# 36 products of a zero tile at the head of TensorE's program, in a recurrent attention and mixture-of-experts layer

## The chip, the cores and the metric

The kernel runs on the 8 NeuronCores of one Trainium2 chip, four to a die. Each core computes its own part of the output and none waits for another. The metric is the device time of the slowest core in microseconds (us); the program is timed in several runs and their median is taken.

## The reference, cut to what matters

```
x = hidden_states                                   # (2, 512, 256)
xn = layernorm(x)
q, k, v = [silu(short_conv(xn @ W, conv_w))  for each of q, k, v]   # 16 heads of 128
g = -exp(A_log) * softplus(xn @ Wfa @ Wfb + dt_bias)                # decay, per head and channel
beta = sigmoid(xn @ Wb)
q, k = l2norm(q) * 128**-0.5, l2norm(k)
per step t:  S = S * exp(g_t);  u = (v_t - k_t S) * beta_t;  S = S + k_t u^T;  o_t = q_t S
s = (rmsnorm(o, o_norm_w) * sigmoid(xn @ Wga @ Wgb)) @ Wo
f = sum over the top 8 of 64 experts of softmax weight * expert(xn)  +  sigmoid(..) * shared expert(xn)
out = x + s * silu(f)
```

All values are float32.

## The kernel before, in words

There are two sequences of 512 rows. A core gives 128 rows of the output, a quarter of one sequence; it takes the rows up to its own (padded to 512 in front with zeros) and runs the recurrence over all of them in 4 chunks of 128, head after head. Eight cores do the same work on different rows.

The program of each engine is written by hand, one list per engine, with semaphores between them. Ahead of the heads stands a **prologue**. SP issues the loads: `xw` (x), the constants, the weights `wab`, the first projection weights `wpc`, the small router and shared-expert weights in `pro`, the masks, the first expert weights `gu`. VectorE takes row means and variances of `xw`, ScalarE the squares and the root, and VectorE writes the normalised rows `xn` in four pieces (L935). TensorE then does, in this order: 8 transposes of `xn` against the identity, in two halves of 4, into the banks `LV` (L592), each half waiting for two more pieces of `xn`; the copies into `xT` are VectorE's (L937) and ScalarE's (L1236). After both copies come `fa` = wab times `xT` with 512 columns (L599), `ga` with 128 (L602), the router's logits with 65 (L606), the shared expert's two products (L610). Then the loop over the heads begins with `project_v` (L377), `project_k` (L369), `project_z` (L363). A matmul of the program in float32 shows as two MATMUL records in the trace, a transpose as one.

From the logits VectorE and ScalarE work out the routing weights. In the turn `i == 4` of TensorE's loop, `finish_prologue` computes beta (L617), clears the bank `ACC` with `mm(ACC[:, :], zeros[:, :], xT[:, 0, :], start=True, stop=False)` (L622), which the running sums of the output add to from then on, transposes the routing weights (L625) and runs the shared expert's last product (L626). ScalarE copies the transposed weights (L1253), SP writes them to memory (`route_rows`), waits for that, and loads them back broadcast to all partitions (`wbc`, twice 1024 KB). Only behind these loads in SP's list stand the loads of the second head's expert weights `gu`.

`zeros` is a 128x128 tile, written by GpSimd as its first instruction of the kernel body (L1346), which raises the semaphore `pro_g` to 1. The bank `ACC` is not touched before L622.

In the loop each head runs: projections, short convolutions, the level products of the in-chunk matrix (L421 to L439), its inverse by 32-wide blocks (L457 to L501), the chunk recurrence (L527 to L557), the experts (L573, L581) and the output product (L566), with five heads in flight. TensorE's list is fixed; an engine that is late delays all that stands behind it.

Of the kernel before, what the change touches and what calls it, by code (L numbers as in the profile page):

```python
# [14 lines left out]
P = 128  # L15
# [13 lines left out]
EXT = SEQ + TAIL  # L29
NX = EXT // CH  # L30
TAPS = 4
QW = TAIL + TAPS - 1
EXPERTS, INNER = 64, 64
PAIRS = EXPERTS // 2
PPU = PAIRS // HEADS
WPC = 8 * P + 3 * TAPS
NORM_EPS, LN_EPS = 1e-6, 1e-5
# [11 lines left out]
def build(nc, x_in, wproj, wout, wab, wrouter, wshared, wsh_down, wgu, wdown, consts_in, masks, route_dram, out):  # L49
    with ExitStack() as ctx:  # L50
        def sb(name, *shape, dt=F32):
            return ctx.enter_context(nc.sbuf_tensor(name, [shape[0], *shape[1:]], dt))

        def ps(name):
            return ctx.enter_context(nc.psum_tensor(name, [P, 512], F32))

        def sem(name):
            return ctx.enter_context(nc.semaphore(name))
# [15 lines left out]
        zeros = sb("zeros", P, P)  # L74
# [85 lines left out]
        IA, CHB, ACC = ps("IA"), ps("CHB"), ps("ACC")  # L160
# [16 lines left out]
        def series(name, parts):  # L177
            counted = sem(name)
            for n, part in enumerate(parts):
                done[f"{name}{part}"] = counted  # L180
                place[f"{name}{part}"] = (len(parts), n)
# [3 lines left out]
        for name in "kvq":  # L185
            series("conv_" + name, range(1, TAPS))
        for name in ("level", "keep_b", "keep_p"):
# [13 lines left out]
        def after(eng, step, u):  # L201

            u = min(u, HEADS - 1)
            if u >= 0:
                per, n = place[step]
                eng.wait_ge(done[step], u * per + n + 1)
# [4 lines left out]
        pro_v, pro_a, pro_p, pro_g = [sem(n) for n in ("pro_v", "pro_a", "pro_p", "pro_g")]  # L211
# [50 lines left out]
        def weight(u, n):  # L262
            return wpc[:, u % 2, n * P:(n + 1) * P]

        def tap_of(u, n, j):
            at = 8 * P + n * TAPS + j
            return wpc[:, u % 2, at:at + 1]
# [87 lines left out]
        def _(pe):  # L355
            mm = pe.matmul
# [23 lines left out]
            def project_q(u):  # L380
# [4 lines left out]
                for k in range(KT):  # L385
                    mm(FB[2][:, 0:QW], weight(u, k), xT[:, k, SEQ - QW:SEQ], start=k == 0, stop=k == KT - 1)
                mm(FB[2][:, 2 * P:2 * P + D], ga[:, :], weight(u, 7), start=True, stop=True)\
# [196 lines left out]

            pe.wait_ge(d_const, 16)
            for h in range(2):
                pe.wait_ge(pro_v, PV_XN + 2 * h)
# [100 lines left out]
        def _(ve):  # L690
            stt, ts, tt = ve.scalar_tensor_tensor, ve.tensor_scalar, ve.tensor_tensor

            def conv_k(u, j):
                if j == 1:
                    after(ve, "tap_k", u)
                else:
                    after(ve, f"conv_k{j - 1}", u)
                stt(kq(u)[:, j:SEQ], FB[1][:, 0:SEQ - j], tap_of(u, 1, TAPS - 1 - j), kq(u)[:, j:SEQ],  # L698
                    ALU.mult, ALU.add).then_inc(done[f"conv_k{j}"], 1)

            def conv_v(u, j):
                if j == 1:
                    after(ve, "tap_v", u)
                else:
                    after(ve, f"conv_v{j - 1}", u)
                stt(act_v(u)[:, j:SEQ], FB[2][:, 0:SEQ - j], tap_of(u, 2, TAPS - 1 - j), act_v(u)[:, j:SEQ],  # L706
                    ALU.mult, ALU.add).then_inc(done[f"conv_v{j}"], 1)

            def conv_q(u, j):
                if j == 1:  # L710
                    after(ve, "tap_q", u)
                else:
                    after(ve, f"conv_q{j - 1}", u)
                q = kq(u)[:, SEQ:EXT]
                stt(q, FB[2][:, TAPS - 1 - j:QW - j], tap_of(u, 0, TAPS - 1 - j), q, ALU.mult, ALU.add)\
                    .then_inc(done[f"conv_q{j}"], 1)
# [332 lines left out]
        def _(ac):  # L1049
# [53 lines left out]
            def tap_q(u):  # L1103
                after(ac, "project_q", u)
                after(ac, "level0", u - 3)
                A(kq(u)[:, SEQ:EXT], FB[2][:, TAPS - 1:QW], ACT.Copy, scale=tap_of(u, 0, TAPS - 1)).then_inc(done["tap_q"], 1)

# [341 lines left out]
```

## Time and profile before

| what | us |
|---|---|
| median of 3 runs | 457.99 |
| lowest and highest run | 457.64, 459.04 |
| time of the profiled execution | 457.73 |
| span of its slowest core (core 3), first to last instruction | 455.8 |
| spans of the other seven cores | 446.8 to 450.1 |
| TensorE busy on core 3 | 402.0 (88%) |
| VectorE, ScalarE, GpSimd busy | 317.8, 298.2, 140.3 |

The time of the profiled execution is 1.9 us above the span of its slowest core; that part lies around the instructions. Where nothing else is said, rows are of core 3. A timeline row gives the start of the first instruction of a group and the stretch to the end of the last, in us; in square brackets is how long the engine was idle before it, and what released it. A matmul's own end is modelled and lies a good quarter to half of a microsecond behind the start of the next, so the pace of a stream is read from start to start.

### The profile page before, as it was taken

How to read it: one execution, taken by the hardware profiler on the slowest of the kernel's cores; microseconds unless marked ns; L12 is line 12 of the kernel's file. 1: busy time of each engine (PE TensorE's matmuls, PEld its weight loads, DVE VectorE, ACT ScalarE, POOL GpSimd, SP SyncE). 2: the span in 40 equal slices, each digit the busy share in tenths (PEclk: the TensorE clock that was granted, in tenths of full speed). 3: DMA queues.
4: the chain of work that ended last, by engine and by line, in shares of the span. 5: the costliest groups of instructions: out<-in, count | busy, mean ns of one | idle time of the engine just before them, and what ended most of it. 6: DMA issues, size and time to landing. Idle time of an engine off the chain costs nothing.

```text
span 455.8 us, 23947 instructions; the slowest of 8 cores (446.8 to 455.8 us)
## 1 busy us (share of the span) xinstructions
PE 402.0 (88%) x9875; PEld 302.7 (66%) x9875; DVE 317.8 (70%) x1097; ACT 298.2 (65%) x676; POOL 140.3 (31%) x267
## 2 busy tenths in 40 slices
PE   0868559999999999999999999999999999898964
PEld 0534247767777777777777777777777777786742
DVE  2351535787888787879797979797878797765412
ACT  3174426596969686868786878787777787651312
POOL 2001213242424242434343333333334334243000
PEclk9996855999999999999999999999999999766655
DMA  7200960303030304030404030403030302000000
GB/s 202 82 0 4 152 174 5 117 6 118 5 131 4 131 5 131 4 130 6 131 4 131 4 131 3 133 3 133 3 132 4 131 4 86 4 14 3 5 10 12
DMA packets 15003, 28.34 MB, mean 62 GB/s; under 512 B 1200, under 2 KB 8624, under 8 KB 14896
## 3 DMA queue, kind: packets, MB, share of 16 engines
q1 hardware_dynamic: 14896, 26.81, 19.9%
q8 instruction: 80, 1.31, 1.1%
q14 instruction: 27, 0.22, 0.2%
HBM read 26.64 MB, written 0.16 MB: 59 GB/s over the span
## 4 chain that ended last, share of the span: by engine, by line
PE 78%; issue 6%; ACT 6%; DMA 5%; DVE 4%; SPq 1%; DVEq 0%; ACTq 0%
PE FB L573 7%; PE LV L435 6%; PE IA L491 6%; PE FB L369 5%; PE FB L377 5%; PE IA L467 5%; PE CHB L527 4%; PE CHB L538 4%; PE CHB L548 4%; PE ACC L581 3%; DMA gu<-wgu 3%; PE LV L421 3%; PE FB L363 2%; PE ACC L566 2%; PE CHB L556 2%
## 5 line engine op out<-in xcount | busy, mean ns | idle before, releaser
L1325 POOL TENSOR_TENSOR kq<-kq,tot 128x256 f32<-128x256 f32 x96 | 65.8, 685 | 232.2 <-PE LV L435 166.5
L1058 ACT ACT_TABLE_LOAD x68 | 87.2, 1283 | 1.9 <-PEq L1441 0.7
L773 DVE TENSOR_TENSOR KpQ<-KpQ,tot 128x320 f32<-128x320 f32 x96 | 50.2, 522 | 16.4 <-PE LV L435 16.3
L1189 ACT ACTIVATE U<-CHB,scal 128x128 f32<-128x128 f32 x64 | 23.3, 365 | 41.7 <-PE CHB L538 41.7
L435 PEld LDWEIGHTS LV<-KpQ,kq 128*32 128x32 f32 x2560 | 29.4, 114 | 26.5 <-issue 17.7
L435 PE MATMUL LV<-KpQ,kq 128*32 128x16 f32 (+1 forms) x2560 | 38.4, 191 | 5.7 <-DVE KpQ L725 3.5
L706 DVE SCALAR_TENSOR_TENSOR act_v<-FB,wpc,act_v 128x511 f32<-128x511 f32 (+2 forms) x48 | 35.7, 743 | 9.0 <-ACT act_v L1101 8.5
L573 PE MATMUL FB<-xT,gu 128*128 128x128 f32 x256 | 36.7, 290 | 2.1 <-DMA gu<-wgu 2.1
L491 PE MATMUL IA<-TP,Ws 32*32 32x16 f32 x2048 | 31.6, 184 | 6.4 <-issue 5.0
L467 PEld LDWEIGHTS IA<-Tr,Bs 32*32 32x32 f32 x2048 | 23.6, 111 | 20.5 <-issue 15.5
L377 PE MATMUL FB<-xT,wpc 128*128 128x512 f32 x64 | 36.2, 651 | 1.1 <-ACT gate L1074 1.1
L573 PEld LDWEIGHTS FB<-xT,gu 128*128 128x128 f32 x256 | 33.7, 205 | 2.9 <-DMA gu<-wgu 2.4
L698 DVE SCALAR_TENSOR_TENSOR kq<-FB,wpc,kq 128x511 f32<-128x511 f32 (+2 forms) x48 | 35.4, 738 | 0.1
L1310 POOL TENSOR_TENSOR tot<-tot 128x160 f32<-128x160 f32 (+2 forms) x96 | 35.1, 365 | 0.0
L491 PEld LDWEIGHTS IA<-TP,Ws 32*32 32x32 f32 x2048 | 24.4, 111 | 14.9 <-issue 9.5
L369 PE MATMUL FB<-xT,wpc 128*128 128x512 f32 x64 | 33.8, 610 | 0.0
L467 PE MATMUL IA<-Tr,Bs 32*32 32x16 f32 x2048 | 30.1, 184 | 1.5 <-issue 1.5
L1148 ACT ACTIVATE Ws<-IA 128x64 f32<-128x64 f32 x64 | 14.1, 220 | 21.8 <-PE IA L467 21.3
L874 DVE SCALAR_TENSOR_TENSOR R<-vT,scal,CHB 128x128 f32<-128x128 f32 x48 | 16.7, 348 | 15.9 <-PE CHB L527 15.4
L527 PE MATMUL CHB<-S,KpQ 128*128 128x128 f32 x96 | 24.4, 340 | 1.6 <-DVE S L885 0.9
L548 PE MATMUL CHB<-U,ksT 128*128 128x128 f32 x96 | 23.9, 334 | 1.4 <-ACT U L1189 1.4
L538 PEld LDWEIGHTS CHB<-R,Tf 128*128 128x128 f32 x96 | 17.5, 213 | 10.2 <-issue 6.2
(175 smaller groups left out, 910.9 us busy)
## 6 DMA issues: line engine op xcount, KB each, us to landing
wpc<-wproj SPq DMA_DIRECT2D x16, 518.0 KB, 5.2
gu<-wgu SPq DMA_DIRECT2D x16, 512.0 KB, 3.9
dw<-wdown SPq DMA_DIRECT2D x16, 256.0 KB, 2.7
wbc<-route_rows SPq DMA_DIRECT2D x2, 1024.0 KB, 13.2
wo<-wout SPq DMA_DIRECT2D x16, 128.0 KB, 3.2
xw<-x SPq DMA_DIRECT2D x1, 512.0 KB, 6.3
pro<-wab SPq DMA_DIRECT2D x1, 256.0 KB, 6.9
mask<-masks SPq DMA_DIRECT2D x1, 224.0 KB, 7.6
```

The lines of the kernel that those rows point to most:

```text
L369: mm(FB[1][:, :], weight(u, 2 + k), xT[:, k, :], start=k == 0, stop=k == KT - 1)\
L377: mm(FB[2][:, :], weight(u, 4 + k), xT[:, k, :], start=k == 0, stop=k == KT - 1)\
L435: m = mm(packed(bank[block_of(b), at:at + n * HT], n, s), k[:, c, b, :], seconds(q[:, c:c + n, b, :], s), start=True, stop=True)
L467: m = mm(split(bank_w[own, c * HT:(c + 1) * HT], s), Bs[own, l, c, :], first(Tr[own, c, :], s), start=True, stop=True)
L491: m = mm(split(bank_t[own, c * HT:(c + 1) * HT], s), Ws[own, c, :], second(TP(u)[own, c, :], s), start=True, stop=True)
L527: mm(ch_r, chunk(KpQ(u), c), S(2 * u + c % 2), start=True, stop=True).then_inc(done[f"old{c}"], 1)
L538: mm(ch_u, Tf(u)[:, c, :], R(2 * u + c % 2) if c else chunk(vT(u), 0), start=True, stop=True)\
L548: mm(ch_s, chunk(ksT(u), c), U(2 * u + c % 2), start=True, stop=True).then_inc(done[f"grow{c}"], 1)
L573: m = mm(FB[0][:, (g * PPU + a) * TAIL:(g * PPU + a + 1) * TAIL], gu[:, u % 2, a, k, g, :], xT[:, k, T0:SEQ], start=k == 0, stop=k == KT - 1)
L773: tt(q, q, by.to_broadcast([P, (EXT - lo) // (2 * s), s]), ALU.mult).then_inc(done[f"queries{l}"], 1)
L1058: ac.preload_act_table_set(name)
L1325: tt(k, k, by.to_broadcast([P, hi // (2 * s), s]), ALU.mult).then_inc(done[f"keys{l}"], 1)
```

## The change

In TensorE's program, ahead of its first wait for the constants, the engine now waits until `zeros` is written and then multiplies it by itself 36 times. Each product has 128 columns, overwrites the first 128 columns of `ACC`, and raises no semaphore; nothing reads the results.

```diff
+WAKE = 36
 ...
+            pe.wait_ge(pro_g, 1)
+            for n in range(WAKE):
+                mm(ACC[:, 0:P], zeros[:, :], zeros[:, :], start=True, stop=True)
             pe.wait_ge(d_const, 16)
             for h in range(2):
                 pe.wait_ge(pro_v, PV_XN + 2 * h)
```

TensorE's program at its start, before: transposes of `xn` into `LV`, then the prologue's products and the first projection.

```order
L592 MATMUL LV<-const_sb,xn 128x128 x8
L599 MATMUL FB<-xT,pro 128x512 x2
L602 MATMUL FB<-xT,pro 128x128 x2
L606 MATMUL CHB<-pro,xT 128x65 x2
L610 MATMUL LV<-xT,pro 64x128 x4
```

The same place now. Lines below the added ones stand 4 lines further down, those above 1 line.

```order
L590 MATMUL ACC<-zeros 128x128 x36
L596 MATMUL LV<-const_sb,xn 128x128 x8
L603 MATMUL FB<-xT,pro 128x512 x2
L606 MATMUL FB<-xT,pro 128x128 x2
L610 MATMUL CHB<-pro,xT 128x65 x2
L614 MATMUL LV<-xT,pro 64x128 x4
```

The 36 products stand ahead of all else; nothing changes its place among the other instructions, on TensorE or elsewhere.

## Rows read from the trace of the kernel before

**Rows 1.** The page: granted TensorE clock in 40 slices; shares of the chain that ended last.

```profile
PEclk9996855999999999999999999999999999766655
...
PE 78%; issue 6%; ACT 6%; DMA 5%; DVE 4%; SPq 1%; DVEq 0%; ACTq 0%
```

**Rows 2.** Spans of cores, and mean granted TensorE clock of each.

```profile
core 0: 449.2 us, clock 0.922
...
core 3: 455.8 us, clock 0.908
...
core 5: 450.1 us, clock 0.918
```

**Rows 3.** Chain that ended last, 0 to 60 us: start, length, what.

```profile
42.78 1.81 DMA route_rows<-xn
...
48.12 14.65 DMA gu<-wgu
```

**Rows 4.** Timeline of TensorE on core 3, from its first instruction.

```profile
12.46 1.94 PE L592 MATMUL LV<-const_sb,xn 128*128 128x128 f32 x8 [12.46 <-DVE xn L935]
15.13 3.75 PE L599 MATMUL FB<-xT,pro 128*128 128x512 f32 x4 [0.73 <-ACT xT L1236]
18.68 1.06 PE L602 MATMUL FB<-xT,pro 128*128 128x128 f32 x4
19.53 0.95 PE L606 MATMUL CHB<-pro,xT 128*128 128x65 f32 x4
20.41 1.17 PE L610 MATMUL LV<-xT,pro 128*64 128x128 f32 x8
21.52 1.98 PE L377 MATMUL FB<-xT,wpc 128*128 128x512 f32 x4
23.34 1.02 PE L369 MATMUL FB<-xT,wpc 128*128 128x512 f32 x2
```

**Rows 5.** The same on core 5, from L599 on.

```profile
14.45 3.46 PE L599 MATMUL FB<-xT,pro 128*128 128x512 f32 x4 [0.73 <-ACT xT L1236]
17.75 0.61 PE L602 MATMUL FB<-xT,pro 128*128 128x128 f32 x4
18.19 0.56 PE L606 MATMUL CHB<-pro,xT 128*128 128x65 f32 x4
18.68 1.09 PE L610 MATMUL LV<-xT,pro 128*64 128x128 f32 x8
```

**Rows 6.** The same on core 0, its first two groups.

```profile
10.07 1.94 PE L592 MATMUL LV<-const_sb,xn 128*128 128x128 f32 x8 [10.07 <-DVE xn L935]
12.75 3.75 PE L599 MATMUL FB<-xT,pro 128*128 128x512 f32 x4 [0.73 <-ACT xT L1236]
```

**Rows 7.** Timeline of core 3: the zero tile and the normalised rows.

```profile
0.74 0.20 POOL L1346 MEMSET zeros<- 128x128 f32 x1 [0.29 <-POOLq L1441]
...
11.58 1.43 DVE L935 TENSOR_SCALAR xn<-xw,pro 128x256 f32<-128x256 f32 x4 [0.60 <-ACT pro L1234]
```

**Rows 8.** Timeline of TensorE on core 3: streams of 128 columns later on.

```profile
30.65 1.05 PE L573 MATMUL FB<-xT,gu 128*128 128x128 f32 x8
31.55 1.02 PE L377 MATMUL FB<-xT,wpc 128*128 128x512 f32 x2
...
50.18 0.63 PE L509 MATMUL FB<-const_sb,act_v 128*128 128x128 f32 x4 [0.24 <-DVE act_v L706]
...
62.81 2.08 PE L573 MATMUL FB<-xT,gu 128*128 128x128 f32 x8 [2.13 <-DMA gu<-wgu]
```

**Rows 9.** Windows of core 3: busy time by engine, PEclk, DMA share, GB/s.

```profile
32.60:36.10 3.50, 0.00 (x0) 0.00 (x0) 1.06 (x3) 3.47 (x6) 0.17 (x1) 1.00 0.00 0
36.10:42.50 6.40, 6.40 (x69) 4.17 (x73) 0.48 (x2) 0.53 (x4) 1.25 (x2) 0.62 0.01 3
...
392.70:406.40 13.70, 12.96 (x232) 11.24 (x233) 8.12 (x29) 8.19 (x19) 3.14 (x7) 0.50 0.01 3
```

**Rows 10.** A window of core 1, same columns (PE, PEld, DVE, ACT, POOL).

```profile
392.00:412.00 20.00, 16.90 (x572) 13.82 (x576) 15.70 (x59) 13.17 (x35) 7.84 (x16) 1.00 0.04 10
```

## The prediction

> **What bounds the kernel now.** I began with the page. The chain that ended last lies on TensorE for 78% of the span, and the granted clock has two valleys, one in the first sixth and one in the last tenth, with full clock between them [rows 1]. So the kernel is a TensorE list, and a microsecond gained ahead of it is kept only if nothing later waits for something else. The changed instructions stand at the very head, so I read the chain of waits of the first 60 us next. It goes from the load of x through the normalisation to TensorE's prologue, on to the routing weights, and then through memory: routing rows written (42.78), and the wait for the second head's expert weights, 14.65 us long, from 48.12 [rows 3]. Those weights stand behind the routing loads in SP's list, so what the prologue saves moves the write of the routing rows, the loads behind it and TensorE's next work earlier by as much, unless the loads then get slower.
>
> Then the timeline of TensorE. Its first instruction starts at 12.46 on core 3 [rows 4] and at 10.07 on core 0 [rows 6]; before that it waits for x. The column of the granted clock reads full speed from the start [rows 1], and there it can't be right: the four records of 512 columns at L599 take 18.68 - 15.13 = 3.55 us from start to start, the four of the same size at L377 only 23.34 - 21.52 = 1.82 [rows 4]. That is the ratio of the two clock levels, 1.2 and 2.4 GHz. TensorE therefore begins at the low one. On core 3 the pace changes within L606 or at its end, about 20.5; on core 5 already in the last record of L599, about 17.5, since that group takes 3.46 instead of 3.75 and L602 behind it 0.44 (18.19 - 17.75) instead of 0.85 (19.53 - 18.68) [rows 4, 5]. So the engine worked for 3 us (17.5 - 14.45) to 5.5 us (20.6 - 15.13) in long products before the clock rose, or, reckoned from the transposes, up to 8.1 us (20.6 - 12.46).
>
> **The added work: when it ends.** 36 products are 72 records, as two records stand for each float32 product here. Their shape is that of L602 and L573. At the low clock a record takes 0.85 / 4 = 0.2125 us (L602), at the high one (31.55 - 30.65) / 8 = 0.1125 us (L573) [rows 4, 8]. The zero tile is written by 0.94 [rows 7], so the stream starts at about 1.0. If the clock rises D after that, D / 0.2125 records run slowly and the rest fast, and the stream ends at 1.0 + 72 x 0.1125 + D x (1 - 0.1125 / 0.2125) = 9.1 + 0.47 D. With D = 3 that is 10.5, with 5.5 it is 11.7, with 8.1 it is 12.9. I take 5, near what core 3 shows, and get 11.4. If the clock never rises, the end is 1.0 + 72 x 0.2125 = 16.3; by the slow stream at 62.81, which takes 2.08 for 8 records, it would be as late as 1.0 + 72 x 0.26 = 19.7 [rows 8].
>
> The stream is hidden behind the load and the normalisation of x, which it does not touch: it needs no DMA, writes a bank that nobody reads until L622 clears it, and only TensorE runs it. The cover ends at 12.46 on core 3 and at 10.07 on core 0. On core 3 nothing is delayed (0, bounds 0 and 0.5). On core 0 the transposes are held up by 1.3 us.
>
> **What becomes faster.** All of it lies on the path, from the transposes to the first projection.
> - Transposes. Now 8 take 1.94 from 12.46. At the high clock a half of four takes 0.63 (L509) [rows 8]. But the second half needs the last piece of `xn`, which is ready at 11.58 + 1.43 = 13.01 [rows 7], so it ends at about 13.7 instead of 14.40: 0.7 gained. The step from there to L599 stays 0.73.
> - L599: 3.55 becomes 1.82, gain 1.73. L602: 0.85 becomes 0.44, gain 0.41. L606: from 20.41 - 19.53 = 0.88 to 18.68 - 18.19 = 0.49, gain 0.39. L610: 1.17 against 1.09, gain 0.08 [rows 4, 5]. Together 2.6.
>
> Core 3 gains 0.7 + 2.6 = 3.3 us. Core 0: its transposes start at 11.4 with all of `xn` ready, take about 0.95 + 0.16, and L599 starts at 11.4 + 1.1 + 0.73 = 13.25 instead of 12.75 [rows 6]; 0.5 lost, 2.3 gained (part of L606 and L610 ran fast there already), 1.8 net. The slowest core is one of the late ones, so its own gain counts first.
>
> **What of it reaches the end.** Up to 36.1 the chain is one of ScalarE, VectorE and short products that are unchanged in length, and moves as a whole. Then the clock falls: TensorE does nothing from 32.6 to 36.1, and between 36.1 and 42.5 the mean granted clock is 0.62, so that 6.4 x 0.38 / 0.5 = 4.9 us of it are low and the fall comes at about 37.6 [rows 9]. That fall follows from idle time which the change leaves in place; it comes again, somewhat earlier or later against the work, worth up to 1 us either way. Next, the loads after the routing. The late cores draw closer to the early ones by 1.5 us, and two neighbours that load 2.5 MB each at the same time may slow each other. A sign that lateness isn't carried in full: core 5 starts its transposes 1.7 after core 0 (14.45 - 12.75 at L599) and ends 0.9 after it [rows 2, 5, 6]. If the whole is carried, core 3 saves 3.3; if half, 1.7. I take 2.7, nearer to the whole since the chain of core 3 passes through every step [rows 3]. The sum against the profiled execution: 455.8 - 2.7 = 453.1 of span, plus the 1.9 around it, 455.0. The median of the runs is 0.3 above the profiled one, so 455.3.
>
> How much the time scatters is set at the end. Core 3 has the low clock for 13.7 us from 392.7, while core 1 has full clock from 392 to 412 [rows 9, 10]; that alone makes most of what core 3 takes more than core 1 (455.8 against 449.6) [rows 2]. All runs of before lie within 1.4 us, so usually some core has this bad luck, and I expect it again. Without it the slowest core would be near 450 before the gain; with a worse one it can lose 2 us.
>
> **A rule weighed.** In the rows, what stands ahead of the rise on core 3 are the 8 transposes and then 5.5 us of float32 products, and the transposes alone brought none [rows 4]. The Trainium skill, in "TensorE: Matmul & The Clock Gate", under Transpose, says that work in transpose mode doesn't count as the engine being busy for its clock. Here the stretch between the end of the stream and L599 holds only transposes and a wait, 11.4 to 14.4 on core 3. By that rule the clock could fall again there, and L599 to L610 would take their old lengths; this is the second rival. By the rows that I go by, it stays up.
>
> **The rivals.**
> 1. The zero products don't raise the clock, or raise it only late. Then the change doesn't do what it says: L592 starts at 16.3 instead of 12.46 on core 3 and instead of 10.07 on core 0, and everything behind is as slow as before. Core 3 ends 3.9 later; core 0 ends 6.2 later, but from 6.6 less [rows 2]. That gives 458.0 + 3.9 = 462, slower. Against it: nothing in the rows ties the clock to values, and the pace of a record depends on its columns alone. For it: no row shows a rise under zeros. It decides from D: where D is over 7.1, the stream ends past 12.46 (9.1 + 0.47 D), and only at D over 14 would the delay eat all of the gain.
> 2. The clock rises and falls again ahead of L599. TensorE's long work pauses there for 14.4 - 11.4 = 3.0 us on core 3. For a fall: the pause from 32.6 brought one. Against: it came at 37.6, 5 us after the last long product [rows 9]. If it falls, L599 to L610 are slow again and only 0 to 0.7 is left: 457.6.
> 3. The gain is made and swallowed, by slower loads behind the routing or by where the late valleys of the clock fall. The price is 1.3 to 3 us of it; the time would be 456.6 to 458.5.
> 4. The gain is made and no core has the long low stretch from 392: 450 to 452.5.
>
> **How the numbers follow.** Forecast, 0.60, with its own range 453 to 456.6. Rival 1, 0.10; rival 2, 0.13; rival 3, 0.12; rival 4, 0.05. The likeliest gives 455.3. The range leaves out rival 1 and rival 4 and reaches from 452.5 to 459.0. A measurement of this kernel can tell about 0.3%, 1.4 us, from no change. Faster than 456.6: the forecast, rival 4 and a little of rival 3, 0.67. Within: rivals 2 and 3, 0.20. Slower: rival 1 and the unlucky edge of the others, 0.13.
>
> **What would show each step.** In the changed profile: the first TensorE instruction at about 1.0; the start-to-start of the zero records going from 0.21 to 0.11 a few microseconds later; its last record at 10.5 to 12.9; transposes 0.11 apart; L599's four records in 1.8 and not 3.6; L377 for the first time at about 18.2 on a core where x comes as late as on core 3, and near 17 where it comes early; the write of the routing rows about 3 us earlier than 42.78; the second head's `gu` landing 2 to 3 us earlier than 62.8. The prediction would be wrong if records stay 0.21 apart to the end, if L599 takes 3.6 again, or if the routing loads take longer by what was gained.

## The result: slower by 3.4%, and a prologue that does what was forecast

| what | before | after |
|---|---|---|
| median, us (lowest to highest) | 457.14 (453.5 to 459.04), 6 runs | 468.63 (465.89 to 472.56), 6 runs |
| ratio to before, 95% interval | | 1.0336 (1.0285 to 1.0387) |
| time of the profiled execution | 457.73 | 468.73 |
| spans of the eight cores | 446.8 to 455.8 | 434.5 to 466.8 |
| mean of the eight spans | 449.5 | 449.3 |

Ratios and their intervals, here and below, leave out executions in which one die ran slow as a whole, medians don't (so these two lie only 2.5% apart where the ratio says 3.4%), and two of the profiled executions below, of 36 small products and of 36 wide with 20 small ones, are such ones. The forecast was 455.3 with a range up to 459.0; the time lies 9.6 us above that range. The last two lines of the table already say something odd. In the profiled execution the eight cores take the same time on average as before, but they no longer agree with each other. These are the spans and clocks of the cores after the change, the answer to [rows 2]:

```profile
core 0: 458.6 us, clock 0.916
core 1: 466.8 us, clock 0.904
core 2: 443.8 us, clock 0.925
core 3: 442.0 us, clock 0.917
core 4: 451.7 us, clock 0.923
core 5: 449.7 us, clock 0.930
core 6: 434.5 us, clock 0.923
core 7: 447.6 us, clock 0.910
```

Core 6 is 12.3 us faster than it was (446.8), core 1 is 17.2 us slower (449.6). The same program runs on all of them.

First the prologue, TensorE's timeline on core 1, the slowest one (lines below the added ones stand 4 further down than in [rows 4]):

```profile
0.99 10.25 PE L590 MATMUL ACC<-zeros 128*128 128x128 f32 x72 [0.99 <-POOL zeros L1350]
11.08 1.04 PE L596 MATMUL LV<-const_sb,xn 128*128 128x128 f32 x8
12.85 1.96 PE L603 MATMUL FB<-xT,pro 128*128 128x512 f32 x4 [0.73 <-ACT xT L1240]
14.64 0.61 PE L606 MATMUL FB<-xT,pro 128*128 128x128 f32 x4
15.08 0.56 PE L610 MATMUL CHB<-pro,xT 128*128 128x65 f32 x4
15.57 1.09 PE L614 MATMUL LV<-xT,pro 128*64 128x128 f32 x8
16.59 1.98 PE L378 MATMUL FB<-xT,wpc 128*128 128x512 f32 x4
```

The 72 records start at 0.99 and are over when the transposes start at 11.08; over the eight cores those start at 10.65 to 11.93. L603 takes 1.96 for its four records where L599 took 3.75, and the first projection starts at 16.59, where it was 21.02 on this core before and 21.52 on core 3 [rows 4]. The chain of waits of the same core, against [rows 3]:

```profile
38.19 2.07 DMA route_rows<-xn
...
44.84 15.71 DMA gu<-wgu
```

The routing rows are written at 38.2, where it was 42.1 on this core before and 42.8 on core 3, and the second head's weights end their wait at 60.6, where it was 63.5 on this core and 62.8 on core 3. Over the eight cores the routing copy of ScalarE ends at 38.7 on average (41.3 before), and the first product on the second head's weights starts at 59.4 (61.2 before). All of that is the gain of the forecast.

Then the heads. From the start of `project_z` of the fourth head to that of the sixteenth the eight cores of before take 275.3 to 279.3 us. After the change they take, core 0 to core 7: 288.5, 293.3, 274.6, 271.1, 280.2, 279.9, 267.8, 271.2. The spread of the spans is made here. The pace of TensorE's records isn't what differs: in the stretches at full clock a record of 128 columns follows the last in 0.112 us on every core, before and after. What differs first of all is waiting. Here is who waited for whom on TensorE from 105 to 360 us (engine, line, waited for, us in total, times, longest), first on core 1 before:

```profile
PE IA L491 <- issue: 3.8, 7, 0.9
PE LV L428 <- issue: 2.6, 3, 1.1
PE IA L467 <- issue: 1.1, 5, 0.3
```

The same core after:

```profile
PE IA L492 <- issue: 12.1, 18, 1.7
PE LV L397 <- issue: 2.4, 7, 0.5
```

And core 6 after:

```profile
PE LV L397 <- issue: 1.6, 6, 0.5
```

"issue" is idle time for which the profile shows no semaphore or engine as the cause. On core 1 it went from 3.8 us at L491 to 12.1 us at the same line (L492 now); on core 6 that line doesn't wait at all. One such wait on core 1, in TensorE's timeline:

```profile
157.54 0.44 PE L468 MATMUL IA<-Tr,Bs 32*32 32x16 f32 x32
157.91 0.46 PE L436 MATMUL LV<-KpQ,kq 128*32 128x16 f32 x32
158.33 0.30 PE L492 MATMUL IA<-TP,Ws 32*32 32x16 f32 x12
159.47 0.36 PE L492 MATMUL IA<-TP,Ws 32*32 32x16 f32 x20 [0.84 <-issue]
```

It stands in the middle of 32 like products that wait for nothing of their own: 12 run, then nothing starts for about a microsecond, then the other 20. No semaphore stands between them in the program. What is left is that the instruction itself wasn't there.

Where the waits pile up, the clock falls as well. This is core 1's clock in 40 slices after the change, the answer to [rows 1]:

```profile
PEclk9986655999999999999999999999997989988575
```

From the fourth head to the sixteenth core 1 has the low clock for 13.7 us (from 353.3 and from 380.6), core 0 for 6.8 and core 4 for 3.4, the other five not at all; before the change only core 2 had it, for 3.4. The waits came first: core 1 has gaps of over 0.6 us from 153.9 on, and its clock stays up until 353.3. So the loss on the slowest core has two parts, the waits and the low clock, which comes later; that the waits bring it on isn't shown. Both are priced below.

**The cause, read from the trace.** The page lists a queue of its own for instructions, before as after:

```profile
q8 instruction: 80, 1.31, 1.1%
```

1.31 MB in 80 packets is 16 KB each. A **record** is one entry of TensorE's list in the trace: half of a float32 product, a transpose, a weight load or a semaphore instruction. I numbered them all from the first one and looked at the index of each gap of over 0.6 us between two starts, from 105 to 360 us. Before the change there are 78 such gaps on the eight cores, 67.2 us in all, and every one has the same index modulo 256, 187 (the expectations below give it as 184 to 191). After it there are 74, and 69 of them, with 64.0 of 68.4 us, have that same index. 16 KB over 256 records is 64 bytes a record, and the 20519 records of a core over 256 are 80.2, the number of packets; in the kernel with 256 records more, further down, there are 81. So TensorE stands still where one packet of its instructions ends and the next begins, a **packet border**, and the gap ends a fixed time after the latest packet has landed: 1.26 to 1.55 us in nine of ten cases, 1.37 and 1.41 in the median. A wait at a border is thus short or absent when the packet was fetched early. It is long when the 256 records ahead of the border went by quickly, or when the fetch began late. Before the change these records took 3.1 us in the median ahead of a gap of over 0.6 us and 4.4 ahead of the other borders. After it they took 3.7 and 4.3, and the packet's transfer began 2.2 us behind the border before where there was a gap, 1.4 elsewhere.

The change adds 144 records (72 for the products, 72 weight loads), which is 0.56 of a packet. Each border moves by 144 records against the program. From one head to the next there are 1276 records (614 of products, as many weight loads, 48 semaphore instructions), 5 x 256 less 4, so a border falls on nearly the same instruction in every head. Before, the borders that cost were at L491, L428 and L467. After, they are at L492 (twice in a head) and L397. Where the borders lie in the program is called the **alignment** from here on.

The Trainium skill, in "Runtime: NRT & Kernel Launch", Instruction fetch mechanics, says that an engine's instructions are streamed in blocks of 16 KiB, 256 instructions, the next being fetched while the current one runs, and that crossing a border is mostly hidden. The block's size agrees with the 1.31 MB in 80 packets and the one index modulo 256. That it is hidden doesn't hold here: before the change already some 8 us of the 255 on a core are gaps of over 0.6 us at borders.

### The profile page after: what moved, and what is told of

Same layout as the page of the kernel before. It is cut to its first block, busy times and chain, and to the rows that moved or that the text cites. A ratio compares the mean times of both kernels' runs of the same rounds, so it can differ in the third digit from the quotient of the medians.

```text
span 466.8 us, 24091 instructions; the slowest of 8 cores (434.5 to 466.8 us)
## 1 busy us (share of the span) xinstructions
PE 413.4 (89%) x9947; PEld 312.3 (67%) x9947; DVE 314.7 (67%) x1097; ACT 298.0 (64%) x676; POOL 137.2 (29%) x267
## 3 DMA queue, kind: packets, MB, share of 16 engines
q8 instruction: 80, 1.31, 1.1%
## 4 chain that ended last, share of the span: by engine, by line
PE 81%; issue 7%; DMA 4%; ACT 4%; DVE 3%; SPq 1%; DVEq 0%; POOL 0%; ACTq 0%; POOLq 0%
PE FB L574 7%; PE FB L378 7%; PE IA L492 6%; PE LV L436 6%; PE IA L468 5%; PE FB L370 5%; PE CHB L528 4%; PE CHB L549 4%; PE CHB L539 4%; PE ACC L582 3%; DMA gu<-wgu 3%; PE LV L422 3%; PE FB L364 2%; PE ACC L590 2%; PE ACC L567 2%
## 5 line engine op out<-in xcount | busy, mean ns | idle before, releaser
L777 DVE TENSOR_TENSOR KpQ<-KpQ,tot 128x320 f32<-128x320 f32 x96 | 46.8, 488 | 16.9 <-PE LV L436 16.9
L492 PE MATMUL IA<-TP,Ws 32*32 32x16 f32 x2048 | 34.1, 185 | 14.6 <-issue 14.2
L574 PE MATMUL FB<-xT,gu 128*128 128x128 f32 x256 | 38.3, 298 | 8.9 <-DMA gu<-wgu 8.9
L1152 ACT ACTIVATE Ws<-IA 128x64 f32<-128x64 f32 x64 | 14.4, 224 | 43.7 <-PE IA L468 42.9
L574 PEld LDWEIGHTS FB<-xT,gu 128*128 128x128 f32 x256 | 35.4, 214 | 9.6 <-DMA gu<-wgu 9.1
L492 PEld LDWEIGHTS IA<-TP,Ws 32*32 32x32 f32 x2048 | 25.7, 111 | 24.1 <-issue 19.9
L378 PE MATMUL FB<-xT,wpc 128*128 128x512 f32 x64 | 38.0, 680 | 1.1 <-ACT gate L1078 1.1
L370 PE MATMUL FB<-xT,wpc 128*128 128x512 f32 x64 | 35.4, 636 | 0.0
L1314 POOL TENSOR_TENSOR tot<-tot 128x160 f32<-128x160 f32 (+2 forms) x96 | 32.9, 343 | 0.0
L854 DVE COPY_PREDICATED TP<-mask,IA 128x64 f32<-128x64 uint32 x64 | 15.2, 237 | 20.8 <-PE IA L492 20.7
## 6 DMA issues: line engine op xcount, KB each, us to landing
wbc<-route_rows SPq DMA_DIRECT2D x2, 1024.0 KB, 14.8
```

The lines of the kernel that those rows point to most:

```text
L370: mm(FB[1][:, :], weight(u, 2 + k), xT[:, k, :], start=k == 0, stop=k == KT - 1)\
L378: mm(FB[2][:, :], weight(u, 4 + k), xT[:, k, :], start=k == 0, stop=k == KT - 1)\
L492: m = mm(split(bank_t[own, c * HT:(c + 1) * HT], s), Ws[own, c, :], second(TP(u)[own, c, :], s), start=True, stop=True)
L574: m = mm(FB[0][:, (g * PPU + a) * TAIL:(g * PPU + a + 1) * TAIL], gu[:, u % 2, a, k, g, :], xT[:, k, T0:SEQ], start=k == 0, stop=k == KT - 1)
L777: tt(q, q, by.to_broadcast([P, (EXT - lo) // (2 * s), s]), ALU.mult).then_inc(done[f"queries{l}"], 1)
```

## The experiments

All times below come with the kernel before on the same chip; three chips were used, so kernels are compared by their ratios. "Small products" are of 32 rows by one column: `mm(ACC[0:TILE, 0:1], zeros[0:TILE, 0:TILE], zeros[0:TILE, 0:1], start=True, stop=True)`; each adds four records, as a wide one does, and next to no work. Three theories stood against each other.

- **A**: the added records shift the packet borders.
- **B**: cores that start closer together slow each other's transfers.
- **C**: the early full clock costs something later.

In the profiles below, the lines of the heads stand one or two further down than in the kernel before (L493 is L491), those of the prologue five to seven (L604 and L606 are L599).

In the cuts of code the constants of the kernels are written out as numbers.

### Records without work, and work with neutral records

36 small products, no wide ones: 144 records.

```diff
+            pe.wait_ge(pro_g, 1)
+            for n in range(36):
+                mm(ACC[0:TILE, 0:1], zeros[0:TILE, 0:TILE], zeros[0:TILE, 0:1], start=True, stop=True)
             pe.wait_ge(d_const, 16)
```

> No wide products at all, only 36 small ones: the same 144 records as in the changed kernel, but over within 2 to 3 us and without enough work to raise the clock. Theory A: the heads are slow as in the changed kernel, and without the prologue's gain the time is 466 to 473 us. Theories B and C: the start is that of the kernel before, so 456 to 459.

Measured: ratio 1.0199 (1.0068 to 1.033), median 469.59 us against 455.61. The start is that of the kernel before, at the low clock, as TensorE's timeline on the slowest core shows:

```profile
0.99 3.99 PE L591 MATMUL ACC<-zeros 32*32 32x1 f32 x72 [0.99 <-POOL zeros L1351]
10.27 1.94 PE L597 MATMUL LV<-const_sb,xn 128*128 128x128 f32 x8 [5.28 <-DVE xn L940]
12.94 3.75 PE L604 MATMUL FB<-xT,pro 128*128 128x512 f32 x4 [0.73 <-ACT xT L1241]
```

The transposes wait for `xn` and not for the small products. Yet the waits of 105 to 360 us are those of the changed kernel (L493 is L491 of before), here on the same core:

```profile
PE IA L493 <- issue: 14.5, 20, 1.7
PE LV L398 <- issue: 2.0, 5, 0.6
```

36 instructions that do nothing, over long before TensorE is needed, cost 2%. B and C are out as the main cause.

64 small products, 256 records, no wide ones (the same edit with 64):

> 64 small products, 256 records, no wide ones. Theory A: the points of fetch are those of before, 456 to 459 us. B and C: the same 456 to 459. It tells whether any added records at the head cost time, or only those that shift the fetches by less than a whole packet: if 256 records cost as much as 144, A falls.

Measured: ratio 1.0017 (0.9973 to 1.0062), median 455.45 against 455.61. More added instructions cost nothing if they make a whole packet. All 74 gaps over 0.6 us stand again at the same index modulo 256, and at the old lines. Heads four to sixteen take 272.8 to 279.0 us.

36 wide and 28 small products behind them, 256 records:

```diff
+            for n in range(36):
+                mm(ACC[:, 0:P], zeros[:, :], zeros[:, :], start=True, stop=True)
+            for n in range(28):
+                mm(ACC[0:TILE, 0:1], zeros[0:TILE, 0:TILE], zeros[0:TILE, 0:1], start=True, stop=True)
```

> The changed kernel with 28 small products (32x32 by one column) behind the 36 wide ones, so that 64 products or 256 records of TensorE (products and weight loads) are added instead of 144. Theory A (the added records move the points of TensorE's list at which the 16 KB packets of the instruction queue are fetched, and the heads then wait for instructions in other places; 256 records of 64 bytes are one whole packet): the points return to where they were before, the heads take 22.5 to 23.5 us on every core as before, and the prologue's gain stays: 453 to 456 us. Theory B (cores that start closer together slow each other's loads and fetches): the start is as close as in the changed kernel, so 465 to 470. Theory C (the early full clock itself, by power or otherwise, costs later): 465 to 470.

Measured: ratio 1.0047 (1.0004 to 1.0089), median 458.5. The loss is gone, as A says, but so is the prologue's gain. The timeline of core 2 shows one reason:

```profile
0.99 10.04 PE L591 MATMUL ACC<-zeros 128*128 128x128 f32 x72 [0.99 <-POOL zeros L1353]
10.96 1.93 PE L593 MATMUL ACC<-zeros 32*32 32x1 f32 x56
12.82 1.09 PE L599 MATMUL LV<-const_sb,xn 128*128 128x128 f32 x8
14.64 3.51 PE L606 MATMUL FB<-xT,pro 128*128 128x512 f32 x4 [0.73 <-ACT xT L1243]
```

The transposes come at full clock (1.09 for 8), and L606 behind them is slow again (3.51 for 4, against 1.96). Between the wide products and L606 lie 3.7 us of small products, transposes and a wait. This is rival 2 of the prediction, made by my padding: on three of the eight cores the clock fell at 14.4 to 14.9 for 3.4 us. The other reason holds on all cores: the small products take 1.9 us and hold the transposes up, which start at 12.6 to 13.8. The median also misses the 453 to 456 that I had named. 28 wide and 36 small, the same edit with other numbers:

> 28 wide and 36 small products, again 256 records. The wide stream ends at 1.0 + 56 x 0.1125 + 0.47 D, with D 3 to 6 as the changed profile shows: 8.9 to 10.2, plus 1 to 2 us of small ones, so no core's transposes wait. Theory A: 452.5 to 456 us, about 1 us better than 36 wide and 28 small. B and C: 465 to 470.

Measured: ratio 0.9987 (0.9939 to 1.0035), median 456.59. Here the clock fell ahead of the prologue's products on five of the eight cores, at 11.7 to 13.6, for 6.8 us. The three on which it stayed up wrote the routing rows at 39.2 to 39.8, the others at 42.1 to 43.5. The three started their transposes at 11.2 to 11.6, the five at 11.6 to 12.6. So with 28 wide products the clock is down again on the cores where x comes late. The median is 1.9 us below that of the other order, where I had expected about 1, and 0.6 above the range that I had named; the two intervals overlap. Both kernels settle the alignment; neither is a fair test of the early clock.

### The padding moved into idle time

From here on the small products stand where TensorE is idle for 3.5 us anyway [rows 9], ahead of the first level product:

```diff
                 run(turn_k, i - 5)
+                if i == 4:
+                    for n in range(SMALL):
+                        mm(ACC[0:TILE, 0:1], zeros[0:TILE, 0:TILE], zeros[0:TILE, 0:1], start=True, stop=True)
                 run(level, i - 4, 0)
```

36 wide at the head, 28 small there:

> The changed kernel with its 36 wide products where they are, and the 28 small ones (32x32 by one column) not behind them but in the idle time of TensorE ahead of the first level product (the idle 3.5 us before the product on line 435 of the kernel before). From there on 256 records are added, so the heads fetch their instructions at the old points; the prologue is that of the changed kernel, whose clock did not fall again. Theory A with the gain carried to the end: heads of 22.5 to 23.5 us and 2.5 to 3 us below the kernel before, ratio 0.994. Theory A with theory D (the prologue's gain is mostly used up by the wait for the routing loads and by the clock's low stretches before the third head): ratio 0.996 to 1.000. Theory B or C: ratio 1.02 or more.

Measured: median 455.46 us of 6 runs (450.04 to 461.49) against 457.19 of the kernel before (449.3 to 461.74), with no interval. The heads are those of before (273.8 to 278.7), all 60 gaps stand at the border, and the routing rows are written at 39.0 on average instead of 41.3. That is not the 1.02 or more of B or C, and how much it gains stays open in this run.

Now other alignments, to see whether the place of the border sets the time. 28 wide at the head, and 4, 20 or 52 small ones in the idle time:

> 28 wide and 4 small ones in the idle time: 128 records, 16 fewer than in the changed kernel. By theory A the border stays within or just behind the same 64 records of the inverse, so the heads are slow: 462 to 470 us. If it is as fast as the kernel before, the place of the border within those 64 records decides.

> 28 wide products at the head and 20 small ones in the idle time: 192 records added for the heads. Theory A says that the time depends on where in a head the packet borders lie: the border that hit the inverse's first product at 144 moves 48 records further up the list, and the others with it. Which way that goes isn't known beforehand: 450 to 472 us. If it is within 0.5% of the kernel before or of the changed kernel it says little; a third level speaks for A.

> 28 wide and 52 small ones in the idle time: 320 records, which is 64 beyond one whole packet. By theory A another alignment: 450 to 472 us, with the stalls over 0.6 us again all at one index of the list modulo 256, that same index 184 to 191. By B and C the same time as the 256-record kernels.

Then with 36 wide, 4 and 20 small ones:

> 36 wide and 4 small, 160 records: 16 more than the changed kernel. Theory A: the border leaves or stays in the inverse's product that it hit at 144 and at 128. If it stays, ratio 1.02 to 1.04; if it is out, near the 192 kernel, 0.98 to 0.99.

> 36 wide and 20 small in the idle time, 224 records: half-way from the good alignment at 192 to that of the kernel before at 256. Theory A: between the two, ratio 0.98 to 1.00, with the long stalls again at one index modulo 256.

Measured, with the kernel before as 0 and the changed one as 144. Gaps are those of over 0.6 us from 105 to 360, summed over eight cores; heads are the fourth to the sixteenth, the fastest and the slowest core.

| records added | kernel | ratio (95%) | gaps, us | heads, us |
|---|---|---|---|---|
| 0 | before | 1 | 67.2 | 275.3 to 279.3 |
| 64 + 256 | 28 wide, 52 small | 1.0359 (1.0235 to 1.0484) | 195.2 | 285.9 to 296.8 |
| 128 | 28 wide, 4 small | 1.0415 (1.0284 to 1.0545) | 105.4 | 276.8 to 292.2 |
| 144 | the change | 1.0336 (1.0285 to 1.0387) | 68.4 | 267.8 to 293.3 |
| 144 | 36 small at the head | 1.0199 (1.0068 to 1.033) | 112.0 | 275.0 to 297.2 |
| 160 | 36 wide, 4 small | 1.0112 (1.0064 to 1.016) | 38.4 | 268.2 to 284.4 |
| 192 | 28 wide, 20 small | 0.9879 (0.9797 to 0.9962) | 36.4 | 269.5 to 273.8 |
| 224 | 36 wide, 20 small | 0.9887 (0.9841 to 0.9933) | 44.3 | 272.0 to 279.0 |
| 256 | 64 small at the head | 1.0017 (0.9973 to 1.0062) | 67.6 | 272.8 to 279.0 |

I had expected 160 to be either like 144 or like 192, and it lies between; 128 and 320 came out worse than the top of what I had named (475.4 and 472.2 us), and 192 better than the lower end (448.3). I had also expected all gaps at one index for 320: there it is 147 of 177; for 128 it is 78 of 87, for 160 41 of 44, for 36 small products at the head 99 of 113, and in the other kernels of the table but the changed one all. The one with the most gaps, 28 wide and 52 small, waits at yet other lines, here on its slowest core from 105 to 360 us:

```profile
PE IA L464 <- issue: 7.0, 4, 2.3
PE IA L469 <- issue: 5.7, 10, 0.8
```

Over 14 kernels, 112 cores in all, I set the length of heads four to sixteen against the gaps of over 0.6 us in the same stretch. The correlation is 0.97, and the line through the points is 268.0 us + 1.04 x gaps. The low clock of the slow cores hides in that: with the time at the low clock in the same stretch as a second term the line is 268.6 us + 0.88 x gaps + 0.34 x time at the low clock, and the correlation is 0.98. For core 1 of the changed kernel that is an estimate of 17.7 us for the waits and 4.7 us for its 13.7 us at the low clock. Core 6 of the changed kernel sits at the foot of it (0.6 us of gaps, 267.8 us), core 1 near the top (20.1 and 293.3).

### What the early clock is worth by itself

Two kernels with 192 records, one without wide products (48 small in the idle time), one with 36 wide and 12 small:

> No wide products; 48 small ones in TensorE's idle time ahead of the first level product, 192 records. Theory A: the alignment alone made the gain of the kernel with 28 wide and 20 small products; heads of 22 to 22.5 us, ratio 0.985 to 0.992. If instead the early clock made it, the ratio is 1.00. The prologue is that of the kernel before: L599 takes 3.75 us.

> 36 wide products at the head as in the changed kernel, and 12 small ones in the idle time: again 192 records for the heads. Against the one without wide products it gives the worth of the early clock alone. If the prologue's gain of 2.5 us reaches the end: 0.005 to 0.006 lower ratio than without wide products, 0.980 to 0.986. If it is lost before the third head: the same ratio.

Measured: without wide products 0.9860 (0.9805 to 0.9915), median 447.58 us; with them 0.9844 (0.9788 to 0.9899), median 446.73. The kernel before had 454.77. The gaps are 20.2 and 20.7 us, all at the one index, the heads 268.4 to 271.9 and 268.7 to 271.8, and no core has the low clock within the heads. I had expected the ratio to be 0.005 to 0.006 lower with wide products; it is 0.0016 lower. The timeline of the one with wide products shows the clock up, and the pad of 12 (24 records, 0.91 us) in the idle time, with 2.70 us of it left behind, on core 5:

```profile
12.01 1.04 PE L597 MATMUL LV<-const_sb,xn 128*128 128x128 f32 x8
13.78 1.95 PE L604 MATMUL FB<-xT,pro 128*128 128x512 f32 x4 [0.73 <-ACT xT L1244]
...
28.50 0.91 PE L648 MATMUL ACC<-zeros 32*32 32x1 f32 x24
32.12 0.66 PE L437 MATMUL LV<-KpQ,kq 128*32 128x16 f32 x32 [2.70 <-DVE KpQ L733]
```

Its waits on core 1 from 105 to 360 us, to be set beside the two lists of core 1 above:

```profile
PE IA L493 <- issue: 2.0, 4, 0.7
PE LV L437 <- issue: 1.3, 6, 0.3
```

So nearly all of the 1.5% comes from the alignment. For the early clock 0.85 us are left in the median, inside both intervals. Averaged over the eight cores of six runs each, the spans are 441.7 and 440.3, a difference of 1.4 us with an interval of 0.1 to 2.8 by the scatter of the runs. In the two profiles the means are: routing copy done at 41.3 and 39.0, the fourth head's `project_z` at 102.3 and 100.7, the sixteenth's at 371.8 and 370.7, the end at 440.7 and 439.3. Of 2.3 us gained ahead of the routing some 1.4 are left at the end. That agrees with an early clock that is worth 1 to 1.5 us, and the slowest core's time alone doesn't settle it.

The kernel with 36 wide and 12 small products beats both kernels of the case: 446.73 us, 1.6% below before by the ratio, and 4.7% below the changed one's 468.63 by medians, these over different chips.

## Why the prediction was wrong

**What bounds the kernel: half right.** That the time is a TensorE list was right. I took the waits of that list from semaphores and loads, and left the lines "issue" unread although they were in the chain of [rows 1] with 6%, as much as ScalarE's and second only to TensorE's. Part of them are the gaps at packet borders: some 8 us of 255 on a core.

**The added work: right, but one cost was left out.** Start at 1.0 (0.99), end between 10.5 and 12.9 (the transposes start right behind the stream, at 10.65 to 11.93 on the eight cores; 11.4 was the forecast), the clock up 3.2 to 5.9 us after the first record. The step that failed is the sentence that the stream is hidden because it needs no DMA, writes an unread bank and runs on TensorE alone. Instructions are fetched too, and the 144 records shift all that follow against the 16 KB packets. I priced this at nothing, and it is worth +3.4% here. I also wrote that "nothing changes its place among the other instructions", which is true of the order and not of the place in memory.

**What becomes faster: right.** L599 from 3.75 to 1.96 (by extent; start to start 3.55 to 1.79), L602 and L606 0.44 from start to start and 0.49, transposes 1.94 to 1.04. The first projection on core 3 starts at 17.44 instead of 21.52: 4.1 gained where 3.3 was forecast, since x came at least 0.5 earlier there.

**What reaches the end: right in kind, a little high.** Forecast 2.7 us. With the alignment held the same, 2.3 us are gained at the routing and 1.4 of the mean span are left, 0.85 in the median of the slowest core. The reserve I made for the loads behind the routing was of the right kind and too small: in the changed kernel the mean gain falls from 2.6 at the routing copy to 1.8 at the second head's first product.

**What sets the scatter: right for before only.** I put the spread of the cores down to the low clock at the end. Before, from the `project_z` of the sixteenth head to the end, core 3 took 74.2 us and the others 67.0 to 69.2. After, all cores take 67.2 to 71.4 there, and the 25 us between the fastest and the slowest core arise in the heads.

**The rivals.** Rival 1 (zeros don't raise the clock) fell with the first rows of the changed profile: the clock rises under zero operands. Rival 2 (it falls again) didn't happen in the changed kernel and did happen when 28 wide products or a pad of small ones left the engine with light work or none ahead of L599. With 36 wide products and the pad in idle time it happened on one core of eight in two of the runs (28 and 20 small ones), from 14.3 and 14.8 for 3.4 us: x came late there, and 3.6 and 4.2 us lay between the last zero record and L604. In the changed kernel that pause was 1.9 to 2.4 us on all cores. The 3.0 us foreseen for core 3 didn't arise, so that the clock stayed up in this profile was in part luck. The Trainium skill's rule in "TensorE: Matmul & The Clock Gate", under "Part 4: PE-mode transpose", that transposes don't count as busy for the clock in the same way, isn't settled by it: in the changed kernel only transposes and a wait lay between 11.08 and 12.85 on core 1 and the clock stayed up, while on the two cores just named idle time came on top of them and it fell. Rival 3 asked for the gain to be swallowed and named the loads; a part of it was. None of them was the mechanism that decided, and the 0.13 that I gave to slower stood for another one.

## What to carry to other kernels

On an engine whose program is long and unrolled and made of many short instructions, a few instructions more or less ahead of a loop shift every later one against the 16 KB packets in which they are fetched, and here that alone is worth from -1.5% to +4%. Test an edit against a version with the same instruction count modulo 256 (padding in idle time), or else the alignment is what gets measured. And read the "issue" waits of the bounding engine: if they stand in the middle of like instructions at one index modulo 256, try a few pad lengths first.

## What the runs showed of the hardware that I had not expected

- TensorE's list stands still at a packet border until 1.26 to 1.55 us after the packet of the instruction queue has landed. A packet takes 0.9 to 1.4 us to transfer. The longest waits on core 1 are 1.7 us in the changed kernel; in the alignment with the most gaps there are waits of 2.3.
- The same program with the same borders can run with and without these waits. Cores 1 and 6 of the changed kernel have the same list; from 105 to 250 us core 1 reaches the border in L492 0.3 to 0.9 us after the latest packet landed where it waits for over 0.6 us, and core 6 reaches it 1.4 to 2.2 us after and doesn't wait. One link is shown. Two borders in a row lie in L492, 256 records or about 3.7 us apart. Where the first was passed without a wait (57 times on the eight cores), the transfer of the next packet began 0.96 us behind it and the second border cost nothing, in the median; where the first waited for over 0.6 us (17 times), it began 2.2 us behind it and the second border cost 1.0. What makes the first fetch late isn't shown by these runs.
- The smallest products aren't free at the low clock: 72 records of 32 rows by one column took 3.99 us at the start of the program, 0.055 each; 56 of them took 1.93 at the full clock. The 40 small records of L397 take 0.71 in all at the low clock. Why they differ wasn't tested.
- Zero operands raise the clock like others: it rose 3.2 to 5.9 us after the first of them on all eight cores, and stayed up for 24 to 27 us.
